# Graph network kernel: edge sweeps written out slot by slot, zeroing of the sum table moved under the first sweep

## The diff under test

- `edge_layer`, its hardware loop and `EdgeSum` are gone. `edge_sweep` (hop1, hop2, gcn1, gcn2) and `sum_x` are written out with `slot_sweep`: static slots, fields read in place from `edge_fields`, one index copy for the whole sweep, semaphores that count tiles, 16 buffers of states and results, larger lags between engines.
- Root, reciprocal and shift run once for four tiles.
- hop1: the state is added on TensorE (a 128x128 diagonal `keep` times the state, a full matmul in front), and the carry goes into row 0 of the gathered rows; the matmul on one row of carry is gone. ScalarE copies the finished sum out; VectorE builds `keep`.
- hop2: the half of x is added on TensorE (`half` times the state) in place of a VectorE operation, and the layer product is taken whole in f32 (two matmuls) in place of the high and low fp32r split (six matmuls and one VectorE subtraction).
- The zeros are written in the sum stage, in pieces of 512 columns, with the scatters 52 tiles behind the gathers. Spare zero rows of `x2_table` are gone.

```diff
-ZERO_COLS = 2048
+ZERO_COLS = 512
+SCATTER_LAG = 52
+SUMS_KEPT = 60
+def sum_x(nc, g):
...
+            for lo in range(0, zero_rows, P):
+                n = min(P, zero_rows - lo)
+                sp.dma_start(flat[lo:lo + n, :], zeros[0:n, :]).then_inc(zeroed, 16)
...
+            def gather(t):
+                wait(pool, summed, t.k - T8 + 1)
+                pool.indirect_dma_start(rows[:, t.b8, 0:D], None, g.x,
...
+            def scatter(t):
+                if t.k == 0:
+                    wait(pool, zeroed, 16 * zero_n)
+                wait(pool, kept_ready, t.k + 1)
...
+            slot_sweep(ET, [(0, gather), (SCATTER_LAG, scatter)])
...
+def edge_sweep(nc, g, phase, table, index, coef, states, self_coef, weights=(), whole=False, relu_first=False,
+               bias=None, result=None, norm=False):
...
+            def total(t):
+                out = sums_ps[t.k % 3][:, 0:D]
+                wait(pe, emptied, t.k - 2)
+                if halves:
+                    wait(pe, loaded[1][t.b16 // 2], t.times(T16, 16))
+                    pe.matmul(out, half[:, :], state[1][:, t.b16, :], start=True, stop=False, skip_group_check=True)
+                if not products:
+                    wait(pe, loaded[0][t.b16 // 2], t.times(T16, 16))
+                    wait(pe, keep_ready, t.k + 1)
+                    pe.matmul(out, keep[:, t.m, :], state[0][:, t.b16, :], start=True, stop=False,
+                              skip_group_check=True)
+                wait(pe, same_ready, t.k + 1)
...
+                wait(pe, carried, t.k)
+                pe.matmul(out, same[:, t.m, :], rows[:, t.b8, :], start=products and not halves, stop=True,
+                          skip_group_check=True).then_inc(summed, 1)
...
+                    if whole:
+                        ins = pe.matmul(out, high[:, t.m, c, :], w[:, c % KC, :], start=False, stop=c == chunks - 1,
+                                        skip_group_check=True)
...
+            slot_sweep(ET, [(3, total)] + ([(8, layer), (5, turn)] if products else []))
...
+            def root(t):
+                if t.m != MS - 1:
+                    return
+                wait(act, var_ready, t.k + 1)
+                four = slice(t.b16 - MS + 1, t.b16 + 1)
+                act.activation(dev[:, four, 0:1], moments[:, four, 1:2], ACT.Sqrt, bias=g.ln_eps[:, :]
...
+            stages = [(6, keep_turned), (3, carry)] if products else [(3, carry), (4, take_sums)]
+            stages += [(17, normalize), (12, root)] if norm else ([(9, finish)] if products else [])
...
+            stages = [(4, mix)] if products else []
+            stages += [(9, add_row)] if norm else []
+            stages += [(7, low_turned)] if products and not whole else []
+            stages += [(9, row_stats), (13, invert)] if norm else []
+            stages += [(2, compare)]
+            stages += [] if products else [(2, keep_self)]
+            stages += [(9, row_moments), (13, shift_by)] if norm else []
```

More of the change, by code:

```diff
@@ L46 @@
 BIG = 1e30
-ZERO_COLS = 2048
+ZERO_COLS = 512
 SKIP = float(1 << 23)
-(KEY, SRC, DSTG, SCAT, ROW, ROW_H, C_APPNP, C_GCN, D_HALF, D_KEEP, D_HALF2, DIS2, EW, LAST, ROW_Z) = range(15)
+(KEY, SRC, DSTG, SCAT, ROW, ROW_H, C_APPNP, C_GCN, D_HALF, D_KEEP, D_HALF2, DIS2, EW, LAST) = range(14)
 NFIELD = 16
@@ L133, in setup @@
         colf = m.sb("colf", [P, P])
-        zeros = m.sb("zeros", [P, ZERO_COLS])
         nt = m.sb("nt", [g.NTP, g.NTR, 4])
@@ L149, in setup @@
         w_turned = m.sem("w_turned")
-        zeroed = m.sem("zeroed")
         init = m.sem("init")
@@ L202, in setup @@
                 edges.append((raw_i[first:first + n_rows, 0, q, 0:1], ends[:, EDGES - 1:EDGES]))
-        zero_rows = N * D // ZERO_COLS
-        zero_n = -(-zero_rows // P)
         block = ctx.enter_context(nc.Block())
@@ L213, in _ @@
                 sp.dma_start(out, src, allow_slow_non_contiguous=True).then_inc(load_e, 16)
[L214 to L219, removed]
             sp.wait_ge(iotas, 3)
-            sp.wait_ge(blank, 8)
+            sp.wait_ge(blank, 7)
             sp.dma_start(g.node_table.rearrange("(p r) c -> p (r c)", p=g.NTP),
@@ L239, in _ @@
             sp.wait_ge(init, 16)
-            sp.wait_ge(zeroed, 16 * (zero_n + 1))
         @block.scalar
@@ L271, in _ @@
             v.memset(g.ln_eps2[:, :], LN_EPS ** 2).then_inc(blank, 1)
-            v.memset(zeros[:, :], 0.0).then_inc(blank, 1)
             v.memset(nt[:, :, 1:3], 1.0).then_inc(blank, 1)
@@ L278, in _ @@
             v.wait_ge(iotas, 3)
-            v.wait_ge(blank, 10)
+            v.wait_ge(blank, 9)
             link(v.tensor_copy(pidf[:, :], pid[:, :]))
@@ L286, in _ @@
             link(v.tensor_scalar(g.p0[:, :], pidf[:, :], 0.0, None, ALU.is_equal))
-            link(v.tensor_scalar(g.zero_at[:, :], g.p0[:, :], float(N + g.EP), None, ALU.mult))
-            v.tensor_scalar(g.notp0[:, :], pidf[:, :], 0.0, None, ALU.not_equal).then_inc(ident_ready, 1)
+            link(v.tensor_scalar(g.notp0[:, :], pidf[:, :], 0.0, None, ALU.not_equal))
+            v.tensor_scalar(g.not_ident[:, :], g.ident[:, :], g.notp0[:, 0:1], None, ALU.mult).then_inc(ident_ready, 1)
             v.wait_ge(ident_ready, 1)
@@ L353, in _ @@
                 link(v.tensor_copy(g.wgat[:, :, D + s * H:D + (s + 1) * H], st_at[:, :, s * P:s * P + H]))
+            link(v.tensor_copy(g.wf_l2[:, :, :], st_l2t))
             link(v.tensor_copy(bias_high[:, :, :], brow[:, :, 0, :]))
@@ L379, in _ @@
                                  ).then_inc(w_turned, 1)
[L385 to L405, removed]
@@ L408 @@
[L408 to L427, removed]
@@ L430, in tile_loop @@
[L430 to L448, removed]
@@ L451 @@
[L451 to L550, removed]
-        pe.wait_ge(self.same_ready[t.m], t.now)
-        pe.wait_ge(emptied[t.m], t.back(MS).now)
-        if self.split:
-            first = isinstance(t.s, int) and t.s == 0 and t.b == 0
-            self.wait_rows(pe, t)
-            ins = pe.matmul(self.ps[t.m][:, 0:D], self.same[:, t.m, :], self.rows[:, t.b, :], start=True, stop=first,
-                            skip_group_check=True)
-            if not first:
-                last = t.back(1)
-                pe.wait_ge(self.carried[last.m], last.now)
-                ins = pe.matmul(self.ps[t.m][:, 0:D], self.same[0:1, t.m, :], self.carry[0:1, last.m, :], start=False,
-                                stop=True, skip_group_check=True)
-            ins.then_inc(self.summed_in_psum[t.m], 1)
-            return
-        if isinstance(t.s, int) and t.s == 0 and t.b == 0:
-            self.wait_rows(pe, t)
-        else:
-            pe.wait_ge(self.carried[t.back(1).m], t.back(1).now)
-        pe.matmul(self.ps[t.m][:, 0:self.width], self.same[:, t.m, :], self.rows[:, t.b, :], start=True, stop=True,
-                  skip_group_check=True).then_inc(self.summed_in_psum[t.m], 1)
@@ new lines, with _, gather, scatter @@
+SCATTER_LAG = 52
+SUMS_KEPT = 60
+def sum_x(nc, g):
+    ET, N = g.ET, g.N
+    W = D + 2
+    with ExitStack() as ctx:
+        m = Memory(nc, ctx, "sum")
+        row_index = m.sb("row_index", [P, ET], I32)
+        to_index = m.sb("to_index", [P, ET], I32)
+        zeros = m.sb("zeros", [P, ZERO_COLS])
+        rows = m.sb("rows", [P, T8, W])
+        same = m.sb("same", [P, MS, P])
+        kept = m.sb("kept", [P, SUMS_KEPT, D])
+        sums_ps = [m.ps(f"sums{k}", [P, 512]) for k in range(MS)]
+        blank = m.sem("blank")
+        zeroed = m.sem("zeroed")
+        index_ready = m.sem("index_ready")
+        gathered = m.sems("gathered", T8)
+        scattered = m.sems("scattered", T8)
+        counts_ready = m.sem("counts_ready")
+        same_ready = m.sem("same_ready")
+        summed = m.sem("summed")
+        carried = m.sem("carried")
+        kept_ready = m.sem("kept_ready")
+        deg_ready = m.sem("deg_ready")
+        zero_rows = N * D // ZERO_COLS
+        zero_n = -(-zero_rows // P)
+        block = ctx.enter_context(nc.Block())
+        @block.sync
+        def _(sp):
+            sp.wait_ge(blank, 1)
+            flat = g.agg_table.rearrange("(a r) d -> a (r d)", r=ZERO_COLS // D)
+            for lo in range(0, zero_rows, P):
+                n = min(P, zero_rows - lo)
+                sp.dma_start(flat[lo:lo + n, :], zeros[0:n, :]).then_inc(zeroed, 16)
+            sp.wait_ge(zeroed, 16 * zero_n)
+        @block.gpsimd
+        def _(pool):
+            limit = pool.alloc_register("sum_limit")
+            pool.reg_mov(limit, N - 1)
+            pool.wait_ge(index_ready, 2)
+            def gather(t):
+                wait(pool, summed, t.k - T8 + 1)
+                pool.indirect_dma_start(rows[:, t.b8, 0:D], None, g.x,
+                                        bass.IndirectOffsetOnAxis(row_index[:, t.k:t.k + 1], 0)
+                                        ).then_inc(gathered[t.b8], 16)
+            def scatter(t):
+                if t.k == 0:
+                    wait(pool, zeroed, 16 * zero_n)
```

(85 more changed lines are left out.)

453 lines of the change are left out of this document (205 added, 248 removed).

## The program it belongs to

```python
# layer 0 (GIN): only its sum over the edges is touched
neigh = segment_sum(x[src], dst)                 # into agg_table
# layer 2 (APPNP), two hops; hop1 and hop2 in the kernel
for _ in range(2):
    msg = segment_sum(norm[:, None] * h[src], dst)
    h = 0.5 * msg + 0.5 * x
h = relu(h) @ W.T + b
# layer 3 (GCN), two layers; gcn1 and gcn2 in the kernel
for l in range(2):
    x_res = x
    agg = segment_sum(norm[:, None] * (x @ W[l])[src], dst) + b[l]
    x = relu(agg + x_res @ resW + resb)
```

## Where the time went without the edit

| | |
|---|---|
| time, median of 3 | 6348.21 us (6345.01 to 6351.01) |
| profiled execution | 6350.26 us, span 6348.5 us |
| PE busy | 5158.8 us (81%) |
| DVE busy | 4213.3 us (66%) |
| ACT busy | 3350.4 us (53%) |
| POOL busy | 3187.4 us (50%) |

### Its profile

One profiled execution on the slowest core, in us unless ns is written; L12 is line 12 of the kernel. 1 busy time (PEld: TensorE's weight loads), 2 busy tenths in 40 slices (PEclk: granted clock), 3 DMA queues, 4 the chain that ended last, 5 costly groups with the idle time before them and its releaser, 6 DMA issues. The chain is left out here.

```text
span 6348.5 us, 115251 instructions
## 1 busy us (share of the span) xinstructions
PE 5158.8 (81%) x29774; PEld 4133.2 (65%) x29774; DVE 4213.3 (66%) x12333; ACT 3350.4 (53%) x6762; POOL 3187.4 (50%) x3294
## 2 busy tenths in 40 slices
PE   0444599999994999999997888799965569998887
PEld 0111488888874888888887777644444458887776
DVE  2333355555555999999995777733388875558887
ACT  0111255555554888888884667611155545545555
POOL 0677544566663555555555766344333323336665
PEclk9999999999997999999998999855599999999999
DMA  8322344444433666666663444355555545544554
GB/s 347 104 87 93 98 131 137 132 130 134 136 116 140 255 254 254 253 254 254 254 254 128 129 124 126 97 174 171 166 176 178 179 153 158 158 153 139 159 162 134
DMA packets 407839, 1060.05 MB, mean 167 GB/s; under 512 B 87521, under 2 KB 91571, under 8 KB 401316
## 3 DMA queue, kind: packets, MB, share of 16 engines
q1 hardware_dynamic: 295514, 835.13, 37.3%
q0 software_dynamic: 105600, 220.64, 12.5%
q10 hardware_dynamic: 6580, 2.64, 0.2%
HBM read 557.64 MB, written 517.16 MB: 169 GB/s over the span
## 5 line engine op out<-in xcount | busy, mean ns | idle before, releaser
L1965 POOL TENSOR_SCALAR dense_rows<-dense_raw,dense_mom,dense_dev 128x256 f32<-128x256 f32 x391 | 472.2, 1221 | 646.0 <-DVE dense_shift L1898 646.0
L495 POOL DMA_INDIRECT hop_rows<-x_table,hop_next_index x400 | 379.7, 949 | 728.8 <-DVE hop_next_index L546 539.2
L570 PE MATMUL sum_sums_psum<-sum_rows,sum_same 128*128 128x258 f32 x400 | 239.8, 703 | 412.9 <-ACT sum_rows L511 273.7
L102 PE MATMUL gin_y_psum<-gin_hid_high,half_w 128*128 128x512 f32 x1568 | 521.7, 402 | 0.8 <-DVE gin_hid_low L1439 0.7
L102 PE MATMUL gin_hid_psum<-gin_x_high,half_w 128*128 128x512 f32 x1568 | 500.2, 390 | 2.4 <-DVE gin_x_low L1444 2.4
L570 PEld LDWEIGHTS sum_sums_psum<-sum_rows,sum_same 128*128 128x128 f32 x400 | 100.3, 312 | 552.0 <-issue 552.0
L1439 DVE TENSOR_TENSOR gin_hid_low<-gin_hid,gin_hid_high 128x512 fp32r<-128x512 f32 x392 | 261.2, 687 | 267.0 <-ACT gin_hid_high L1470 266.7
L1876 DVE BATCH_NORM_STATS2 dense_stats<-dense_raw 128x6 f32<-128x256 f32 (+1 forms) x1173 | 412.3, 414 | 10.1
L779 DVE TENSOR_TENSOR gcn_turned_low<-gcn_turned_psum,gcn_turned_high 128x512 fp32r<-128x512 f32 x400 | 275.1, 688 | 215.4 <-ACT gcn_turned_high L691 215.4
L1464 ACT ACTIVATE gin_hid<-gin_hid_psum,all_b_col 128x512 f32<-128x512 f32 x392 | 269.4, 687 | 238.9 <-DVE gin_hid_low L1439 171.5
L495 POOL DMA_INDIRECT gcn_rows<-x_table,gcn_next_index x200 | 189.2, 946 | 328.0 <-DVE gcn_next_index L546 246.1
(11 more groups left out here) (286 smaller groups left out, 17848.7 us busy)
## 6 DMA issues: line engine op xcount, KB each, us to landing
x_table<-dense_rows SPq DMA_DIRECT2D x291, 512.0 KB, 2.7
hop_state<-x_table SPq DMA_DIRECT2D x300, 256.0 KB
x_table<-hop_res SPq DMA_DIRECT2D x200, 256.0 KB, 2.8
gcn_state<-x_table SPq DMA_DIRECT2D x200, 256.0 KB
gin_x<-in_x_dram SPq DMA_DIRECT2D x97, 512.0 KB
gin_agg<-agg_table SPq DMA_DIRECT2D x97, 512.0 KB
y_table<-gin_y SPq DMA_DIRECT2D x97, 512.0 KB
dense_y<-y_table SPq DMA_DIRECT2D x97, 512.0 KB
```

Source lines behind the costliest of these rows:

```text
L102: m = pe.matmul(out, lhs[a], rhs[b], start=first and n == 0, stop=last and n == 2, skip_group_check=True)
L495: pool.indirect_dma_start(self.rows[:, t.b, 0:D], None, self.table, bass.IndirectOffsetOnAxis(self.next_index[:, t.b:t.b + 1], 0)).then_in ...
L570: pe.matmul(self.ps[t.m][:, 0:self.width], self.same[:, t.m, :], self.rows[:, t.b, :], start=True, stop=True, skip_group_check=True).then_ ...
L1965: ins = pool.tensor_scalar(rows2[0:t.parts, t.par, r, :], raw[0][0:t.parts, r, :], mom[0:t.parts, 0, r, 0:1], dev12[0:t.parts, 1, 1, r:r + 1],
```

## Expected

Each sweep was priced by its own limit: POOL for the sum, PE for hop1 and gcn1, VectorE for hop2 and gcn2. Gains of 20, 155, 125, 20 and 95 us sum to 415 us, 5935 us, shaded to 5960 us, range 5870 to 6120.

## On the chip

The edit saved 8.5% of the run time.

The changed kernel took 5809.95 us (median of 8; 5803.40 to 5821.76) against 6348.61 us (median of 8) for the kernel before: ratio 0.9152, 95% interval 0.9139 to 0.9165. It is 539 us faster; forecast were 388 us, and the range ended 60 us above the measured time.

A forecast was written before the change was run, and what follows sets the result against it.

The forecast's parts named there:

- Hop1, clock: In hop1, half of the passes have one row of weights at clock 0.50; with full rows the clock was expected to rise.
- Hop1, size: In hop1, DMA (1.3 us) and the POOL issue (1.25 us) then bound a tile, near 1.5 us: 155 us back.
- Hop2: VectorE bounds hop2; operations leave it, PE becomes the limit at 2.1 to 2.3 us a tile: 125 us back.
- slow case: All-fp32 passes hold hop2's clock at 0.50; hop2 grows by 350 us, hop1 gains nothing, 6560 us; any slower result 0.06.
- Gcn2: Gcn2 goes from VectorE's 3.15 us a tile to POOL's two issues, 2.6 us: 95 us back.
- Gcn1: Gcn1 stays PE-bound (498 of 500 us) and loses only the loop's seams: 20 us back.
- Setup and sum: POOL bounds the sum at 1.30 us an issue; setup ends about 105 us earlier, zeros delay scatters: only 20 us back.
- the caution: On the whole kernel's time: the 415 us sum gives 5935 us, shaded to 5960 us.
- hop1 at half clock: Only hop1 stays at half clock, kernel near 6100 us; called more likely than the 6560 us case, no chance of its own.

## Afterwards

### Why the prediction was right in direction and too small

The measured gain is 539 us (ratio 0.9152, 0.9139 to 0.9165). Its main cause is that in hop1, the first of the two hops of layer 2, all four TensorE passes of a tile now use 128 rows, where two of the four used one row. That raised the granted clock from 0.50 (1.2 GHz) to 1.00 (2.4 GHz) and took the sweep from 469 to 262 us, 207 of the 539 us. The second is that hop2 and gcn2, the two sweeps that end in a layer norm, are written out with their hand-overs some tiles apart: of their 264 us, about 147 came from the lags (how many tiles one step of the work runs behind another, and the order that goes with them), 98 from the end of the hardware loop, 17 from taking the root, reciprocal and shift for four tiles at once and 3 from work moved to TensorE. The forecast was a gain of 388 us; these are its steps.

**Hop1, clock: the rows were right, the number of passes was not considered.** The forecast said that passes on one row keep the clock at 0.50 and full rows raise it. In the kernel before PE was busy in all of a window of 230 us at clock 0.50. With nothing changed in it but the carry matmul, taken on 128 rows of which 127 hold zeros, the clock went to 1.00, hop1 from 469 to 271 us and the kernel from 6348 to 6155 us. In the changed kernel with a one-row carry put back (and the state added on VectorE), the clock was 0.50 and hop1 took 470 us, as before. So the written-out schedule didn't raise the clock. Full rows are not all: with the state added on VectorE, which leaves TensorE two full-row passes a tile and busy 211 of 310 us, the clock stayed at the 0.50 where the sweep ahead of it (GAT) had left it, hop1 took 360 us and the kernel 5915 us. Adding the state on TensorE costs two more passes and wins 98 us. The forecast spoke of full rows alone; that the change also leaves four passes a tile was in its favour by luck.

The Trainium skill, "TensorE: Matmul & The Clock Gate", section "What's actually happening", says that the gate is set by how busy the engine has been recently. Read as time alone, that disagrees with this trace: in the kernel before the engine was busy for 230 of 230 us at the lower level, and the measurement decides.

**Hop1, size: a term was mis-sized.** The forecast put a tile at 1.5 us, by adding a margin to 1.3 us of DMA time (share 0.57 of 2.3 us). The tile takes 1.25 us, which is the POOL issue and its gap (0.95 and 0.30 us), with the DMA engines at 0.98. No margin was due: 207 us came back instead of 155, the largest part of the miss.

**Hop2: right limit afterwards, wrong reason, and too little.** The forecast gave hop2's gain to VectorE operations that leave, two of 0.42 us and three quarters of the small ones, put PE, the new limit, at 2.1 to 2.3 us a tile, and took 125 us, about what 2.3 us gives. PE is full, at 2.06 us, and 169 us came back. But with the two operations of 0.42 us back on VectorE hop2 took 435 us against 432 us. Step by step, as lengths of hop2:

| hop2 | us | step |
|---|---|---|
| kernel before | 601 | |
| written out; lags, roots and work on VectorE as before | 539 | -62 |
| with the lags of the change | 453 | -87 |
| with roots by fours | 435 | -17 |
| with work moved to PE | 432 | -3 |

The steps are worth this in this order alone: what the moved work gives with short lags was not measured. The step of the forecast that failed is that a busy VectorE was read as a VectorE full of work. Busy share was 515 of 580 us, but the operations were strung on each other: with short lags a row's statistics began 0.45 us behind the sum that wrote the row (0.44 us in the kernel before) and its moments 0.46 us behind the statistics (0.61 us in the kernel before), while neighbours that don't need each other start 0.33 us apart. The first 62 us came with the writing out: no copies of fields and indices (two operations per four tiles), fewer instructions for semaphores and registers between operations, no seams of the loop, and 16 buffers of states and results in place of 8. These were not measured apart. The forecast's slow case, that f32 passes hold hop2's clock at 0.50, did not come: it was 1.00.

**Gcn2: the sum was right, 95 us, and so was the limit afterwards.** POOL's gather and scatter, each about 1.0 us with 0.30 us between, give 2.6 us a tile (367 issues in 480 us). The forecast's 3.15 and 2.6 us a tile would give 110 us for 200 tiles, so the exact hit of its 95 us is in part luck. The same two steps as in hop2 show there: 643 us before, 608 written out with short lags, 547 with long ones; roots by fours change nothing (547 and 548 us), since VectorE is not the limit. What held the sweep at 643 us was, as in hop2, the loop and the hand-overs, and not only the work of VectorE that the forecast named.

**Gcn1: right.** It was and is full of PE work: 17 us against 20 forecast.

**Setup and sum: the mechanism was right, a term was off.** Forecast were 20 us, measured 44. The POOL issue's 1.30 us held to the hundredth: 347 issues in 451 us after the zeros were down. But the first gather went out at 51 us, not 75 (the keys' broadcast, issued at 159 us behind the zeros in the kernel before, goes out at 23 us), and the last zeros landed at 206 us, not at 230; the 24 us between the two are the whole difference.

**The rest.** The untouched stages took 8 us less; they differ by up to 19 us between executions. And 27 us of the miss are the caution that took the sum from 415 to 388 us: hop1 at half clock was held possible, which with a one-row carry is 6025 us, and the shading served neither that case nor the other.

### What to carry to other kernels

Where matmuls run at the lower clock although the engine is never idle, look at how many rows of the array they use: a carry on one row, padded with zeros to 128 rows, took 193 us off this kernel. Full rows alone need not be enough: with two full-row passes a tile in place of four, hop1's clock stayed at 0.50. Read an engine's busy share together with the starts of its operations: if each one needs the result of the one before, put a few tiles between them before moving work to another engine; here that gained 87 us in one sweep, and moving the work, once the operations stood apart, 3 us. When preparation is moved under a stage that is bound by an in-order queue, count what the queue can issue before it needs the preparation: 129 us won ahead of the sum became 44.

### What the runs showed of the hardware beyond that

- Rows of zeros count: with 127 rows of zeros in a carry tile the granted clock of hop1 was 1.00, as in the changed kernel.
- A VectorE operation that waits on the one just in front of it starts about 0.12 us later than one that doesn't (0.45 against 0.33 us behind a 128x256 operation). The Trainium skill, "VectorE: DVE Perf Modes", section "The DRAIN you can't avoid", reports that a semaphore after each of eight copies cost nothing; for neighbours of which one needs the other's result, these runs show a cost. Three such pairs per tile (statistics behind the sum, moments behind the statistics, shift behind the reciprocal) make up 0.37 of the 0.45 us that hop2's tile gains by the lags; for gcn2 the 0.32 us wait for ScalarE's root comes on top.
- The clock rises soon, once the passes allow it: in the padded kernel it was 0.50 in the first 4 us of hop1's passes, 0.89 in the next 4 and 1.00 from then on.
- The granted clock of a window and the length of its passes don't always go together. The sum sweep's windows say 1.00, yet two full-row passes took 1.20 us there, about as long as in hop1 at 0.50; no run here shows why, so the two are best read side by side. From the changed kernel:

```profile
402.34 1.20 PE L777 MATMUL sum_sums_psum<-sum_rows,sum_same 128*128 128x258 f32 x2 [2.44 <-ACT sum_rows L792]
```
